# One half row more, one key stack, and a re-ordered projection in a yat attention with a feed-forward branch beside it

## The edit

In the projection: the values' and blocks' squares and distance bases go through three buffers, and ScalarE makes them two blocks ahead; the product with the inverse goes from VectorE to GpSimd, the scale and bias from VectorE to ScalarE, which applies them twice (once into float32, once rounded into the first part); for the values, GpSimd's scaling goes to ScalarE, and VectorE's second addition goes too. The three parts of a block are stored once each (three stores instead of eight), in three buffers. The norms are summed by one matmul per block with the selector as weights into 16 rows of PSUM, over the four blocks of a group, and turned to columns afterwards. In the attention: seven half rows of weights instead of three whole rows, with SCORES, ROW, TURN, WEIGH, TAKE_OUT and FOLD each two larger; one key stack instead of two, loaded in eight slices of 512 keys at the switch of the head, and the eight stacked blocks of keys and queries are put together by the loads (eight loads instead of one).

```diff
-PARTS_STORED = 16 * NB
+PARTS = 3
+PARTS_STORED = 16 * PARTS
...
 def sp_project(sp, dram, t, s, xload):
...
         if k:
             g, i, n, c = BLOCKS[k - 1]
-            b = (k - 1) % 2
+            b = (k - 1) % 3
             sp.wait_ge(s["low"], k)
-            for blk, part in enumerate(part_order[n]):
-                sp.dma_start(dram[n + "stack"][c * HPC:(c + 1) * HPC, blk * DH:(blk + 1) * DH, g * G:(g + 1) * G],
+            for part in range(PARTS):
+                sp.dma_start(dram[n + "stack"][c * HPC:(c + 1) * HPC, part * DH:(part + 1) * DH, g * G:(g + 1) * G],
                              t["parts"][part][:, b, :]).then_inc(s[f"parts{b}_stored"], 16)
...
 def pool_project(pool, t, s, keep):
...
+    def add_bias(i):
+        b = i % 2
+        if i == 0:
+            pool.wait_ge(s["w_sums"], 4)
+        pool.wait_ge(s["v_scaled"], i + 1)
+        pool.tensor_tensor(vaug[:, i, :, 0:DH], y[:, b, 0:D].rearrange("p (h d) -> p h d", h=H),
+                           t["brow"][:, :].rearrange("p (h d) -> p h d", h=H), ALU.add).then_inc(s["v_done"], 1)
+
...
+    def quotient(k):
+
+        b = k % 2
+        pool.wait_ge(s["inv"], k + 1)
+        pool.tensor_tensor(dsq[:, k % 3, :], dsq[:, k % 3, :], den[:, b, :], ALU.mult).then_inc(s["y0"], 1)
+
+    def rest(k):
+        b = k % 2
+        pool.wait_ge(s["y"], k + 1)
+        pool.wait_ge(s["high"], k + 1)
+        if k >= 2:
+            pool.wait_ge(s["low"], k - 1)
+        pool.tensor_tensor(r1[:, b, :], y[:, b, :], parts[0][:, k % 3, :], ALU.subtract).then_inc(s["rest0"], 1)
+
+    def low(k):
+        b = k % 2
+        pool.wait_ge(s["mid"], k + 1)
+        if k >= 3:
+            pool.wait_ge(s[f"parts{k % 3}_stored"], PARTS_STORED * (k // 3))
+        pool.tensor_tensor(parts[2][:, k % 3, :], r1[:, b, :], parts[1][:, k % 3, :], ALU.subtract).then_inc(s["low"], 1)
+
+    for k in range(NBLK + 2):
         if k < NBLK:
-            b = k % 2
...
+        dve.scalar_tensor_tensor(out=den[:, b, 0:D], in0=dot_ps[i % 4][:, 0:D], scalar=-2.0, in1=dd[:, i % 3, 0:D],
                                  op0=ALU.mult, op1=ALU.add).then_inc(s["v_den"], 1)
         dve.wait_ge(s["v_den"], i + 1)
-        dve.tensor_scalar(den[:, b, 0:D], den[:, b, 0:D], t["xsq"][:, i:i + 1], None,
-                          ALU.add).then_inc(s["v_dist"], 1)
-        dve.wait_ge(s["v_dist"], i + 1)
...
+    def take_sums(k):
+
+        g = k // 4
+        if k % 4 == 3:
+            dve.wait_ge(s["norm_ps"], k + 1)
+            if g:
+                dve.wait_ge(s["sums_turned"], g)
+            dve.tensor_copy(t["nT"][:, :], ps[6][0:H, :]).then_inc(s["sums_taken"], 1)
+
...
             dve.wait_ge(s["v_y0"], T)
-        dve.scalar_tensor_tensor(out=den[:, b, :], in0=dot_ps[k % 4][:, :], scalar=-2.0, in1=dd[:, b, :],
+        dve.scalar_tensor_tensor(out=den[:, b, :], in0=dot_ps[k % 4][:, :], scalar=-2.0, in1=dd[:, k % 3, :],
                                  op0=ALU.mult, op1=ALU.add).then_inc(s["den"], 1)
         dve.wait_ge(s["den"], k + 1)
         dve.reciprocal(den[:, b, :], den[:, b, :]).then_inc(s["inv"], 1)
-        dve.wait_ge(s["inv"], k + 1)
         if k >= 2:
-            dve.wait_ge(s["y_sq"], k - 1)
-            dve.wait_ge(s["rest0"], k - 1)
-        else:
-            dve.wait_ge(s["v_done"], T)
-        dve.tensor_tensor(y[:, b, :], dsq[:, b, :], den[:, b, :], ALU.mult).then_inc(s["y0"], 1)
-        dve.wait_ge(s["y0"], k + 1)
-        dve.tensor_scalar(y[:, b, :], y[:, b, :], t["bcol"][n][:, c:c + 1], scale[:, i:i + 1],
-                          ALU.add, ALU.mult).then_inc(s["y"], 1)
-        if k:
-            norm_sums(k - 1)
-    norm_sums(NBLK - 1)
...
 def act_project(act, t, s):
...
+    def scale_values(i):
+        b = i % 2
+        act.wait_ge(s["v_y0"], i + 1)
+        act.activation(y[:, b, 0:D], y[:, b, 0:D], ACT.Copy, scale=t["scale"][:, 2:3]).then_inc(s["v_scaled"], 1)
+
+    act.wait_ge(s["w_sums"], 1)
+    act.wait_ge(s["x_norm"], T)
+    act.wait_ge(s["power"], POWER_OPS)
+    def prepare_values(i):
+        if i >= 3:
+            act.wait_ge(s["v_den"], i - 2)
+        act.activation(t["dd"][:, i % 3, 0:D], t["wrow"][:, :], ACT.Identity,
+                       bias=t["xsq"][:, i:i + 1]).then_inc(s["v_dist"], 1)
+        act.wait_ge(s["v_dot"], i + 1)
+        if i >= 3:
+            act.wait_ge(s["v_y0"], i - 2)
+        act.activation(dsq[:, i % 3, 0:D], dot_ps[i % 4][:, 0:D], ACT.Square).then_inc(s["v_sq"], 1)
+
+    prepare_values(0)
     for i in range(T):
-        b = i % 2
-        act.wait_ge(s["v_dot"], i + 1)
...
     def squares(k):
...
         act.wait_ge(s["dot"], k + 1)
-        if k >= 2:
-            act.wait_ge(s["y0"], k - 1)
+        if k >= 3:
+            act.wait_ge(s["high"], k - 2)
         else:
             act.wait_ge(s["v_y0"], T)
-        act.activation(dsq[:, b, :], dot_ps[k % 4][:, :], ACT.Square).then_inc(s["dot_sq"], 1)
+        act.activation(dsq[:, k % 3, :], dot_ps[k % 4][:, :], ACT.Square).then_inc(s["dot_sq"], 1)
         act.wait_ge(s["x_sums"], g + 1)
-        if k >= 2:
-            act.wait_ge(s["den"], k - 1)
-        act.activation(t["dd"][:, b, :], ps[2][:, :], ACT.Identity,
+        if k >= 3:
+            act.wait_ge(s["den"], k - 2)
+        else:
+            act.wait_ge(s["v_den"], T)
+        act.activation(t["dd"][:, k % 3, :], ps[2 + g % 2][:, :], ACT.Identity,
                        bias=t["wcol"][:, i * DC + c:i * DC + c + 1]).then_inc(s["dist_base"], 1)
...
+    def finish(k):
+
+        g, i, n, c = BLOCKS[k]
+        b = k % 2
+        bias, scale = t["bcol"][n][:, c:c + 1], t["scale"][:, i:i + 1]
+        act.wait_ge(s["y0"], k + 1)
+        if k >= 2:
+            act.wait_ge(s["rest0"], k - 1)
+        if k >= 3:
+            act.wait_ge(s[f"parts{k % 3}_stored"], PARTS_STORED * (k // 3))
+        if k < 2:
+            act.wait_ge(s["v_done"], T)
+            act.wait_ge(s["w_sums"], 4)
+        act.activation(y[:, b, :], dsq[:, k % 3, :], ACT.Identity, bias=bias, scale=scale).then_inc(s["y"], 1)
+        act.activation(parts[0][:, k % 3, :], dsq[:, k % 3, :], ACT.Identity, bias=bias, scale=scale).then_inc(s["high"], 1)
+
     squares(0)
+    squares(1)
     for k in range(NBLK):
-        b = k % 2
-        if k + 1 < NBLK:
-            squares(k + 1)
+        if k + 2 < NBLK:
+            squares(k + 2)
+        finish(k)
...
     def norms(k):
+
         g, i, n, c = BLOCKS[k]
         pe.wait_ge(s["y_sq"], k + 1)
-        if i == 0 and c == 0:
-            pe.wait_ge(s["sel"], 3)
+        if k % 4 == 0:
+            pe.wait_ge(s["sel"], 4)
             if g:
-                pe.wait_ge(s["nsum"], 2 * g)
-        for j in range(4):
-            col = (i * 4 + j) * H + c * HPC
-            mm = pe.matmul(ps[7][:, col:col + HPC], t["ysq"][:, k % 2, j * P:(j + 1) * P], t["sel"][:, :],
-                           start=True, stop=True)
-        mm.then_inc(s["norm_ps"], 1)
-
-    dots(0)
-    dots(1)
+                pe.wait_ge(s["sums_taken"], g)
+        pe.matmul(ps[6][0:H, :], t["sel"][:, (1 - c) * HPC:(1 - c) * HPC + H], t["ysq"][:, k % 2, :],
+                  start=(k % 4 == 0), stop=(k % 4 == 3)).then_inc(s["norm_ps"], 1)
+
...
-NW = 3
+NW = 7
 NROT = 3
 NPT = 6
-SCORES = 14
-ROW, TURN, WEIGH = 9, 10, 12
-TAKE_OUT, FOLD = 20, 21
+SCORES = 16
+ROW, TURN, WEIGH = 11, 12, 14
+TAKE_OUT, FOLD = 22, 23
...
 
-    return {"kst": [sb(f"k_stack{i}", [P, S], BF16) for i in range(2)],
...
-            "w": [sb(f"weights{i}", [P, S]) for i in range(NW)],
...
-ATTEND_SEMS = """k_loaded0 k_loaded1 q_loaded0 q_loaded1 q_loaded2 q_loaded3 heads_stored consts_set
+ATTEND_SEMS = """k_loaded0 k_loaded1 v_loaded q_loaded0 q_loaded1 q_loaded2 q_loaded3 heads_stored consts_set
...
 def half_row(t, k):
-    n, u = divmod(k, 2)
-    return t["w"][n % NW][:, u * HALF:(u + 1) * HALF]
+    return t["w"][k % NW]
+
+
+def score_piece(t, m):
+    return half_row(t, m // 4)[:, m % 4 * G:(m % 4 + 1) * G]
...
 def sp_attend(sp, dram, t, s, ffn):
-    def load_head(h):
-        b = h % 2
+    def load_keys(h, j):
+
+
+        if h:
+            sp.wait_ge(s["filled"], SLOT["S", 8 * (NT * h - 1) + j] + 1)
+        if 4 * h + j // 2:
+            sp.wait_ge(s[f"k_loaded{j % 2}"], 16 * NB * (4 * h + j // 2))
+        for blk, part in enumerate(K_PARTS):
+            sp.dma_start(t["kst"][blk * DH:(blk + 1) * DH, j * G:(j + 1) * G],
+                         dram["kstack"][h, part * DH:(part + 1) * DH,
+                                        j * G:(j + 1) * G]).then_inc(s[f"k_loaded{j % 2}"], 16)
+
+    def load_values(h):
         if h >= 2:
-            sp.wait_ge(s["filled"], SLOT["S", 8 * NT * (h - 1) - 1] + 1)
             sp.wait_ge(s["weighed"], 8 * NT * (h - 1))
-        sp.dma_start(t["kst"][b][:, :], dram["kstack"][h]).then_inc(s[f"k_loaded{b}"], 16)
-        sp.dma_start(t["va"][b][:, :, :],
```

(197 more changed lines are left out.)

47 lines of the change are left out of this document (15 added, 32 removed).

## The computation

```python
xn = _layernorm(x)                              # x: (1, 4096, 256), float32
# _yat_dense(x, w, b, alpha), for q, k and v:
dot = x @ w
dist = jnp.sum(x * x, axis=-1, keepdims=True) + jnp.sum(w * w, axis=0) - 2.0 * dot
y = dot * dot / (dist + EPS) + b
y = y * (jnp.sqrt(jnp.float32(dout)) / jnp.log(jnp.float32(1 + dout))) ** alpha
# attention, 16 heads of 16
sq = jnp.einsum('bqhd,bkhd->bhqk', q, k) ** 2
nsum = (qn + kn).transpose(0, 2, 1)[..., None]  # qn, kn: sums of q*q and k*k in a head
w = softmax(sq / (nsum - 2.0 * sq + EPS))
attn = jnp.einsum('bhqk,bkhd->bqhd', w, v).reshape(B, S, D) @ wo + bo
return x + attn + _L0_ffn_ref(xn, ...)          # two layers of local attention and a gated MLP
```

## The kernel as it stood

| quantity | before |
| --- | --- |
| time, median of 3 runs (lowest to highest) | 8449.44 us (8446.2 to 8456.08) |
| time of the profiled execution | 8437.41 us |
| its span in the profile | 8435.7 us |
| PE, share of the span busy | 90% |
| VectorE (DVE) | 88% |
| GpSimd (POOL) | 85% |
| ScalarE (ACT) | 79% |
| mean granted TensorE clock | 0.973 of full speed |

### Its profile

The page is one execution under the profiler, slowest core; times in us unless marked ns, Lnnn a source line. Parts: engine busy times, 40 slices in busy tenths (PEclk is TensorE's granted clock), DMA queues, the critical chain, the costliest instruction groups (busy, mean ns, idle before and its releaser), DMA issues.

```text
span 8435.7 us, 190473 instructions
## 1 busy us (share of the span) xinstructions
PE 7588.8 (90%) x70400; PEld 4898.4 (58%) x70400; DVE 7407.1 (88%) x11015; ACT 6651.4 (79%) x13815; POOL 7174.6 (85%) x6846
## 2 busy tenths in 40 slices
PE   6579999999999999999999999999999999999998
PEld 3245556556556655655655566565555656555555
DVE  7679889988988998898898899889989888988986
ACT  2378888888888888888888888888888888888885
POOL 4388888888888888888888888888888888888885
PEclk7689999999999999999999999999999999999999
DMA  3610000000000000000000000000000000000002
GB/s 84 160 44 7 15 7 15 8 6 16 7 15 7 15 7 6 15 8 15 7 18 24 8 15 8 15 7 7 15 7 15 7 15 7 7 15 7 8 6 86
DMA packets 311172, 160.64 MB, mean 19 GB/s; under 512 B 219534, under 2 KB 305124, under 8 KB 308196
## 3 DMA queue, kind: packets, MB, share of 16 engines
q1 hardware_dynamic: 310244, 148.46, 6.4%
HBM read 85.48 MB, written 62.91 MB: 18 GB/s over the span
## 4 chain that ended last, share of the span: by engine, by line
PE 27%; POOL 22%; DVE 21%; issue 16%; ACT 12%; DMA 0%; SPq 0%; DVEq 0%; POOLq 0%; ACTq 0%
DVE weights L785 9%; PE rotating_ps L645 8%; POOL pair L849 6%; DVE inverse_ps L775 5%; ACT weights_T L716 4%; POOL weights L843 4%; PE second_ps L1173 4%; PE rotating_ps L649 3%; POOL quad L851 3%; PE out_ps L660 3%; PE rotating_ps L631 3%; ACT weights L699 2%; POOL oct L855 2%; DVE f_top L1407 2%; DVE f_ntop L1412 2%
## 5 line engine op out<-in xcount | busy, mean ns | idle before, releaser
L716 ACT ACTIVATE weights_T<-rotating_ps 128x512 f32<-128x512 f32 x4096 | 2511.3, 613 | 1209.0 <-PE rotating_ps L649 1191.1
L699 ACT ACTIVATE weights<-rotating_ps,score_unit 128x512 f32<-128x512 f32 x4096 | 2895.8, 707 | 35.3 <-PE rotating_ps L631 35.3
L849 POOL TENSOR_TENSOR pair<-weights 128x1024 f32<-128x1024 f32 x1024 | 2423.1, 2366 | 485.6 <-issue 315.2
L645 PE MATMUL rotating_ps<-ident,weights 128*128 128x128 f32 x16384 | 2611.0, 282 | 241.1 <-ACT top_row L710 128.8
L645 PEld LDWEIGHTS rotating_ps<-ident,weights 128*128 128x128 f32 x16384 | 1876.4, 145 | 888.4 <-ACT weights_T L716 243.5
L758 DVE RECIPROCAL inverse_ps<-oct 128x256 f32<-128x256 f32 x1024 | 1802.7, 1760 | 386.5 <-POOL oct L855 311.7
L785 DVE CUSTOM_DVE_ANT_1 weights<-weights,inverse_ps,row_top 128x1024 f32<-128x1024 f32 x1536 | 1898.4, 1236 | 14.3 <-issue 0.7
L631 PE MATMUL rotating_ps<-k_stack,q_stack 128*128 128x512 bf16 x4096 | 1586.3, 388 | 217.8 <-ACT weights_T L716 184.5
L843 POOL TENSOR_SCALAR weights<-weights 128x1536 f32<-128x1536 f32 x1024 | 1508.9, 1474 | 94.7 <-ACT weights L699 8.9
L649 PE MATMUL rotating_ps<-top_row,minus_ones 128*128 128x512 bf16 x4096 | 1569.2, 383 | 0.0
L775 DVE TENSOR_TENSOR inverse_ps<-inverse_ps,pair 128x512 f32<-128x512 f32 x2048 | 1427.3, 697 | 125.0 <-DVE row_top L785 2.9
(11 more groups left out here) (215 smaller groups left out, 8030.6 us busy)
## 6 DMA issues: line engine op xcount, KB each, us to landing
scratch_qstack<-part SPq DMA_DIRECT2D x128, 128.0 KB
scratch_kstack<-part SPq DMA_DIRECT2D x128, 128.0 KB
k_stack<-scratch_kstack SPq DMA_DIRECT2D x16, 1024.0 KB, 5.1
q_stack<-scratch_qstack SPq DMA_DIRECT2D x512, 32.0 KB, 1.8
scratch_values<-values SPq DMA_DIRECT2D x16, 512.0 KB, 7.3
head_values<-scratch_values SPq DMA_DIRECT2D x16, 512.0 KB, 6.0
f_rope_in<-in_rope SPq DMA_DIRECT2D x64, 128.0 KB, 2.2
x_tiles<-in_x SPq DMA_DIRECT2D x8, 512.0 KB, 7.5
```

What stands on the lines that cost most here:

```text
L645: pe.matmul(out[:, j * P:(j + 1) * P], w[n % NW][:, c * P:(c + 1) * P], const["ident"][:, :], start=(j == 0), stop=False, is_transpose=Tru ...
L699: act.activation(w[n % NW][:, j * G:(j + 1) * G], bank(("S", 8 * n + j))[:, :], ACT.Square, scale=keep["unit"][:, tile, h:h + 1]).then_inc ...
L716: act.activation(pt[m % NPT][:, :], bank(("T", m))[:, :], ACT.Exp).then_inc(s["emptied"], 1)
L849: pool.tensor_tensor(pair[:, :], d[:, 0:Q2], d[:, Q2:HALF], ALU.mult).then_inc(s["pairs"], 1)
```

## Timing with the edit

Run time went up by 1.3%.

The kernel became slower: 8560.08 us (median of 4; 8556.7 to 8565.1) against 8447.82 us, ratio 1.0132, 95% interval 1.0114 to 1.0149. The profiled execution took 8556.7 us, its span is 8555.2 us against 8435.7 us; the mean granted clock fell from 0.973 to 0.961.

The account below looks back on a forecast made before the run. It took the projection as held by ScalarE's wait for part stores, no engine near full, and the attention by TensorE, busy 186.51 of 200 us. Savings of about 100 us and 60 us gave 8290 us (8180 to 8375).

Parts of the forecast that it names:

- the strongest way to a slower end: Attention, head switches: eight slice reloads at each of 15, 1.5 us a slice, lose 180 us; about 8530 us; slower 0.06.
- Second term: Attention: the extra half row lengthens the way from scores to turned weights by four steps; gain 0.7%, 60 us.
- this wait: Attention: TensorE waits for ScalarE to empty one of three PSUM banks, and those stay three.
- the row tops: Attention: the rows' maxima turned into a row; TensorE hardly waits for them, 1.3 us in 1000.
- The projection: Before the attention: fewer stores and moved work take 32 blocks from 8.0 to 4.8 us each, about 100 us.
- the forecast of -160: Whole kernel: about 100 us saved in the projection and 60 us in the attention.

## Looking back

### Why the prediction was wrong

8290 us was forecast (8180 to 8375), faster with a chance of 0.90; it became 8560 us, 1.3% slower.

*Main cause: SyncE's DMA starts at the head switch.* The change loads a head's keys with 64 small DMAs (eight slices of eight blocks) into the one stack, between the last scores of one head and the first of the next. SyncE makes one start every 0.46 us; a row is over in 15 us. The row at the switch took 24.5 us instead of 14.6 us, 148 us in 15 switches, and the first head began 22 us later. With two slices instead of eight (16 starts, same bytes, same stack) the kernel took 8389.6 us, 170 us less, which is more than the whole loss of 112 us. The failing step was to leave the reload out of the sum: the prediction named it as the strongest way to a slower end, at 1.5 us a slice or 180 us, near what was measured, but gave slower a chance of 0.06. It could have been priced: in the trace of the kernel before, SyncE's starts of query loads took 0.32 us each, and 64 of them are 20 us, longer than a row.

```profile
L594 SPq DMA_DIRECT2D q_stack<-scratch_qstack x512: 319/320/3596, 426.0 to 8278.2; - x171
```

The Trainium skill (DMA: Bandwidth & Descriptors, "Anatomy of one DMA") puts the sequencer's dispatch at about 50 ns and most of a DMA's fixed cost into the completion, for DMAs that GpSimd issues. For the DMAs here, which SyncE issues, it is otherwise: a start held the queue for 0.42 us, and that, not the landing (1.7 us), set the rate. The measurement decides.

*Second term: "I give this 0.7%, 60 us", for the half row more.* The sign was wrong: with two slices, putting the six offsets back to the old ones saved 65 us (8389.6 to 8324.5). The offsets are two opposite terms: the scores two pieces further ahead gained 192 us (8324.5 to 8133.0), and the five later offsets cost 257 us on top of that. The prediction treated them as slack, which can shrink waits or do nothing. Slack there was: VectorE's wait for products fell from 33.4 to 3.2 us per 1000, and the share of TensorE and ScalarE in the chain of waits rose from 39% before to 92% with all six offsets. But an offset also moves the work of these two against the feed-forward windows at fixed steps. With the five later offsets TensorE waited longer, before it transposed the weights, for ScalarE to empty one of the three PSUM banks: 321.8 us in 7000 with all six, against 97.6 us with the scores ahead only. The prediction named this wait and had it unchanged, since the banks stay three. It also read that TensorE hardly waits for the row tops (1.3 us per 1000); that counts VectorE's part alone, and for ScalarE's copy of them TensorE waited another 14.8 us per 1000 before.

```profile
PE rotating_ps L645 <- ACT top_row L710: 14.8, 14, 2.0
```

The clock adds a part of unknown size. In one place, after two waits for ScalarE of 1.00 and 1.35 us, TensorE ran on at the lower level of its clock (1.2 instead of 2.4 GHz): four of these transposing matmuls took 1.12 us instead of 0.66. In the Trainium skill (TensorE: Matmul & The Clock Gate, "HAM oscillation") a kernel's clock falls in its waits for DMA; in this place the trace shows such a fall behind waits for ScalarE, with a granted clock of 0.80 and 0.78. By the clock's records, over heads 2 to 15 it was at the lower level for 119 us before, 440 us after, 287 us with two slices, 116 us with the old offsets as well, and 38 us with the scores ahead only. But the clock does not order the runs: with only the later offsets the lower level held 232 us and the kernel took 8544.8 us, and with the feed-forward branch two steps later besides it held 396 us and the kernel took 8383.3 us. At half the clock, the 249 us between 38 and 287 cost at most some 125 us of the 257 (an estimate that takes TensorE as busy and on the path all that time).

*The projection: right, in its mechanism too.* 100 us were forecast from blocks that go from 8.0 to 4.8 us; they went from 7.76 to 4.57 us, the wait for stores from 112.3 us (25 blocks) to 16.7 us (29 blocks). The work before the blocks brought 20 us more (the first block's reciprocal starts at 131.5 instead of 151.7 us), which the sum had at nothing; a part of that was lost again behind the blocks. With two slices and the old offsets, when only the projection, the loads and the weight buffers differ, the first exponential came 107.6 us earlier and the kernel took 113 us less than before.

In spans of the profiled executions, the change as it stands is thus, run by run: projection and loads -109.7 us (8435.7 to 8326.0), scores further ahead -193.0 (to 8133.0), later offsets +254.0 (to 8387.0), 64 key starts a head instead of 16 +168.2 (to 8555.2). That is +119.5. With the offsets in the other order, these two would be +217.2 for the later ones and -156.2 for the scores. Against the forecast of -160 the reload brings 168 us that were not in the sum, the offsets are 121 us worse, and the projection is 10 us better.

### What to carry to other kernels

Count the DMA starts that one queue must make inside a window, multiply by the time of a start in the trace, and compare it with the window, as for an engine; few large loads can beat many small ones of the same bytes. Change step offsets of an interleaved pipeline one at a time: a lead for the producer and a lag for the consumer are the same slack in buffers, but here one gained 2.3% and the other cost 3.2%. Look then for the wait that grew: here it was the one before the turned weights, 97.6 us in 7000 with the lead alone and 321.8 us with both.

### What the runs showed of the hardware

A start of a small DMA from SyncE lasted 0.42 us (16 partitions), and the starts followed each other every 0.46 us; a query load over 128 partitions took 0.32 us to start. The larger slices, four times the bytes a DMA, started no slower (0.42 us), and the kernel before started a whole key stack, 1 MB over 128 partitions, in 0.38 us: in these forms the cost is by the start and not by the byte. With eight slices a head, then with two:

```profile
L656 SPq DMA_DIRECT2D k_stack<-scratch_kstack x1024: 302/420/1748, 308.3 to 7950.8; - x171
```

```profile
L653 SPq DMA_DIRECT2D k_stack<-scratch_kstack x256: 302/420/1526, 309.8 to 7776.4; - x128
```
